# A fused attention and mixture-of-experts kernel: its first block's work shared out anew over four engines, and the first expert's weight pieces spread over the rounds

## The chip, the cores and the metric

The kernel runs on one core of a Trainium2 chip. The metric is the device time of one execution in microseconds, as the median of several runs. TensorE (PE), VectorE (DVE), ScalarE (ACT), GpSimd (POOL) and SyncE (SP) each run their own instruction queue in order; semaphores tie them together.

## The reference, cut to what matters

4096 tokens of 256 numbers are normalised. Two things are added to the input: a linear attention in chunks of 64 with 16 heads, whose queries and keys are products of two features, and a mixture of 8 experts with top-p weights.

```python
x = L0_attn_x                               # (16, 256, 256)
xn = _layernorm(x, axis=-1)
# attention, per head of 16
q = (q @ fq1_w.T + fq1_b) * (q @ fq2_w.T + fq2_b)
k = (k @ fk1_w.T + fk1_b) * (k @ fk2_w.T + fk2_b)
# o = inter-chunk state + causal scores in a chunk, then rms norm, then @ wo.T
# experts
probs = softmax(x @ router_w.T); w = top_p(probs, 0.9)
y = (silu(x @ gate_w[e].T) * (x @ up_w[e].T)) @ down_w[e].T
out = out + y * w[:, e:e + 1]
x = x + attn(xn) + ffn(xn)
```

## The kernel before

The work has two phases. The first takes the tokens in eight blocks of 512 (rounds 0 to 7 of the attention and the router), the second takes the experts in tiles of 256 gathered tokens. Every large product is made exact by splitting each operand into a high part (`..._hi`, rounded to the matmul type) and a low part (`..._lo`, the rest) and adding three products: this is `product`, lines 1200 to 1202. ScalarE makes nearly all high parts, VectorE or GpSimd the low ones.

The order on each engine is written out by hand. What the change touches:

- **The opening** (before round 0). SyncE loads block 0 of the input into `xa`, the small vectors `smalls`, the weights of queries and keys (`nat`, semaphore `natural`), then `wvr` and `wo` (lines 282 to 286). TensorE multiplies the identity 12 times (warming, line 1443), then makes four fused weights out of `nat` and `feat` (line 1449, order `fused_order`), with the transposes of block 0 (line 1208) behind the second. VectorE makes the statistics of the block (`norm_stats`), the four `feat` (line 1039), and the factors of the norm (`norm_refine`, lines 793 to 796). ScalarE applies the norm to the four tiles of `xna` (line 566), then copies the fused weights' high parts (`fused_hi`, line 680) and the high part of the transposed tokens (`front`, line 529). VectorE makes their low parts: `fused_lo` (line 1052) for the first two, `tokens_low` (`xT_lo`, line 801), then `fused_lo` for the other two, and then splits `wvr` and `wo` (lines 1065 to 1071). GpSimd builds the masks, and once `xstat_ok` is there, sets `idx_acc`, `idx_all` and `vz` to zero (lines 376 to 378).
- **The first projections** of a block (`project`) wait for `xlo_ok` (both `xT_lo`) and one `fused_ok` each. `q` and `k` of the half (lines 814 and 821) then let TensorE go on to `values_logits`.
- **The round** of VectorE: masked scores (line 829), softmax of the router (835 to 843), the choice of experts (`choose`, 852 to 864: `c_gt`, `c_eq`, `cum`, `sel`, `wgt`), the state `kv` (925), the next block's statistics, and `slots` (871 to 900).
- **The round** of GpSimd: low parts of the normed outputs (`on_lo`, line 383), the residual (`yout`, line 421), low parts of the squares (`sq_lo`, 427) and of the next block's tokens (413).
- **The first expert's weights** are 3072 columns, in `PIECES` = 8 pieces of `PW` = 384 columns. SyncE loads them behind the opening (line 297), ScalarE makes their high parts in round 0 (line 585), and GpSimd their low parts (line 390), all eight after round 0's share of GpSimd. The opening tile of the expert phase waits for all eight (`wsplit`).

Of the kernel before, what the change touches and what calls it, by code (L numbers as in the profile page):

```python
# [24 lines left out]
P = 128  # L25
NT = 4096
D = 256
# [62 lines left out]
def build(nc, x, wqk_nat, small, wvr, wo, wffn, out):  # L90
    ctx = ExitStack()
    with ctx:
# [112 lines left out]
        def sb2(name, shape, dt=F32):  # L205
# [49 lines left out]
                 "gathered xg_free ghi_ok glo_ok gu_ps silu_ok h_free hhi_ok hlo_ok y_ps ya_ok yd_ok "  # L255
                 "wt_ok scattered_a scattered_b pool_gate dve_gate pe_gate act_gate whi_ok "
                 "first_slots first_low first_right first_ps first_in rest_right")
# [6 lines left out]
         gathered, xg_free, ghi_ok, glo_ok, gu_ps, silu_ok, h_free, hhi_ok, hlo_ok, y_ps, ya_ok, yd_ok,  # L264
         wt_ok, scattered_a, scattered_b, pool_gate, dve_gate, pe_gate, act_gate, whi_ok,
         first_slots, first_low, first_right, first_ps, first_in, rest_right) = [sems[n] for n in names.split()]
# [14 lines left out]
        def _(sp):  # L281
            sp.dma_start(xa[:, :, :], x_blk[0]).then_inc(x_in, DMA)
            sp.dma_start(smalls[:, :], small).then_inc(small_in, DMA)
            sp.dma_start(nat, wqk_nat).then_inc(natural, DMA)
            sp.dma_start(wvr_raw, wvr).then_inc(vo_in, DMA)
            sp.dma_start(wo_raw, wo).then_inc(vo_in, DMA)
# [3 lines left out]

            sp.wait_ge(xn_ok, 1)
            tokens_out(0)
# [43 lines left out]
        def _(pool):  # L336
# [24 lines left out]
            g.tensor_scalar(head_mean[:, :], head_mask[:, :, :].rearrange("p h d -> p (h d)"), 1.0 / DK, None,  # L361
                            ALU.mult).then_inc(masks, 1)
            g.memset(ones_bf[:, :], 1.0)
            g.memset(eps[:, :], RMS_EPS)
# [20 lines left out]

            def first_low_piece(piece):

                pool.wait_ge(whi_ok, piece + 1)
                cols = slice(piece * PW, (piece + 1) * PW)
                g.tensor_tensor(w_lo[0][:, cols], w_raw[:, cols], w_hi[0][:, cols].bitcast(F32),  # L390
                                ALU.subtract).then_inc(wsplit, 1)
# [37 lines left out]

            squares_low(0, 0)  # L430
            tokens_low(1)
            squares_low(0, 1)
            for piece in range(PIECES):
                first_low_piece(piece)
            with pool.Fori(0, NBLK - 2) as s:
                outputs_low(s, 0)
                outputs_low(s, 1)
                add_residual(s, 0)
                add_residual(s, 1)
                squares_low(s + 1, 0)  # L440
                tokens_low(s + 2)
                squares_low(s + 1, 1)
# [59 lines left out]
        def _(act):  # L502
# [56 lines left out]
            def norm_apply(s, first=False):  # L559

                act.wait_ge(xstat_ok, s + 1)
                if not first:
                    act.wait_ge(table_in, DMA * s)
                    act.wait_ge(xt_ps, KC * s)
                for t in range(TT):
                    last = a.activation(xna[:, t, :], xa[:, t, :], ACT.Identity, bias=nmr_x[:, t:t + 1],
                                        scale=rstd_x[:, t:t + 1])
                last.then_inc(xn_ok, 1)

# [203 lines left out]
        def _(dve):  # L773
# [259 lines left out]
            chain = Chain(dve, dve_step, None)  # L1033
            norm_stats(0, chain)

            dve.wait_ge(small_in, DMA)
            dve.wait_ge(masks, 1)
            for f, bank in fused_order:
                v.tensor_tensor(feat[:, f, :].rearrange("p (h d) -> p h d", h=HH), head_mask[:, :, :],
                                smalls[:, f * DK:(f + 1) * DK].unsqueeze(1).to_broadcast([P, HH, DK]),  # L1040
                                ALU.mult).then_inc(feat_ok, 1)
            norm_refine(0, chain)
            for par in range(2):
# [12 lines left out]
            fused_lo(0)  # L1056
            fused_lo(1)
            for c in range(KC):
                tokens_low(0, c, S)
            fused_lo(2)  # L1060
            fused_lo(3)
# [133 lines left out]
        def _(pe):  # L1195
# [8 lines left out]
            def transposes(s, c, banks=xt_banks):  # L1204

                pe.wait_ge(xn_ok, s + 1)
                for t in range(TT):
                    last = nc.tensor.transpose(banks[c][:, t * P:(t + 1) * P], xna[:, t, c * P:(c + 1) * P], ident[:, :])
                last.then_inc(xt_ps, 1)

            def project(bank, f, half, tokens_of=None):
# [233 lines left out]
            for i, (f, bank) in enumerate(fused_order):  # L1445
                pe.wait_ge(feat_ok, i + 1)
                for kc in range(KC):
                    for hc in range(2):
                        last = mm(bank[:, kc * D + hc * P:kc * D + hc * P + P], nat[:, f // 2, hc, kc * P:(kc + 1) * P],
                                  feat[:, f, :], start=True, stop=True)  # L1450
                last.then_inc(fused_ps, 1)
                if i == 1:
                    for c in range(KC):
                        transposes(0, c, S)
            pe.wait_ge(fused_ps, 4)
# [134 lines left out]
```

## Time and profile before

| | before |
|---|---|
| median of 3 runs | 728.93 us (727.97 to 729.03) |
| the profiled execution | 728.76 us |
| its span | 726.9 us |
| TensorE busy | 699.5 us, 96% |
| VectorE, ScalarE, GpSimd busy | 68%, 58%, 49% |
| TensorE's share of the chain that ended last | 90% |
| granted TensorE clock, mean | 0.989 |

The span is that of the instructions; the execution's own time has 1.9 us around it. A busy share is a mean over stages: where the chain is TensorE's, the idle time of another engine costs nothing. Times in the timeline are microseconds from the span's start. A group in a list or timeline is named by line, engine, operation and tiles; "[0.65 <-ACT xna L566]" says that the engine stood idle for 0.65 us before it and what released it. PEld is TensorE's weight load.

### The profile page before, as it was taken

What the parts mean: (1) busy time and instruction counts of PE and PEld (TensorE: products, weight loads), DVE (VectorE), ACT (ScalarE), POOL (GpSimd) and SP (SyncE); (2) the same over time, 40 slices, a digit from 0 to 9 for tenths busy, and PEclk for the clock granted to TensorE, in tenths of its full rate; (3) what the DMA queues carried; (4) which work ended last, traced back from release to release, by engine and by line L of the source; (5) the groups of instructions that cost most, each with busy time, mean ns of one, the idle gap of its engine ahead of it and who ended that gap; (6) DMA issues with size and microseconds to landing.
All of it is one profiled execution on the core that took longest, in us unless ns stands there. A gap on an engine that the chain in (4) does not pass through costs nothing.

```text
span 726.9 us, 19061 instructions
## 1 busy us (share of the span) xinstructions
PE 699.5 (96%) x6664; PEld 653.3 (90%) x6665; DVE 493.7 (68%) x1135; ACT 421.7 (58%) x999; POOL 354.1 (49%) x297
## 2 busy tenths in 40 slices
PE   8989999999999988999999999999999999999992
PEld 7768888888888867999999999999999999999992
DVE  5798898988988876656557557556656656657551
ACT  4756667666666626556556556556545556556551
POOL 3073331423334334555655565555656565556652
PEclk9999999999999989999999999999999999999997
DMA  4412130312214221635535445434534535533342
GB/s 147 146 31 60 60 116 12 105 58 59 82 34 134 56 73 36 157 65 108 105 59 118 89 64 120 88 62 104 103 59 102 102 64 104 102 66 59 59 59 28
DMA packets 51290, 59.13 MB, mean 81 GB/s; under 512 B 9280, under 2 KB 47680, under 8 KB 51264
## 3 DMA queue, kind: packets, MB, share of 16 engines
q0 software_dynamic: 19200, 26.64, 22.4%
q1 hardware_dynamic: 32064, 32.16, 14.9%
q8 instruction: 14, 0.23, 0.1%
q14 instruction: 12, 0.10, 0.0%
HBM read 37.15 MB, written 21.63 MB: 81 GB/s over the span
## 4 chain that ended last, share of the span: by engine, by line
PE 90%; DVE 5%; issue 2%; ACT 1%; DMA 0%; POOL 0%; DVEq 0%; ACTq 0%; POOLq 0%
PE A L1200 12%; PE A L1201 11%; PE A L1202 11%; PE ring L1200 10%; PE ring L1201 10%; PE ring L1202 10%; PE ring L1275 4%; PE ring L1248 3%; PE S L1200 3%; PE S L1202 3%; PE S L1201 3%; PE A L1472 3%; PE S L1248 1%; PE ring L1258 1%; PE A L1342 1%
## 5 line engine op out<-in xcount | busy, mean ns | idle before, releaser
L469 POOL DMA_INDIRECT out<-ybuf,s_idx x98 | 158.5, 1617 | 77.7 <-DVE ybuf L1112 60.6
L459 POOL DMA_INDIRECT xg<-gather_table,g_idx x98 | 98.8, 1008 | 107.7 <-ACT g_idx L710 92.4
L1138 DVE TENSOR_TENSOR h_lo<-h,h_hi 128x256 fp32r<-128x256 f32 x196 | 83.4, 425 | 81.6 <-ACT h_hi L742 81.5
L742 ACT ACTIVATE h_hi<-h 128x256 fp32r<-128x256 f32 x196 | 81.9, 418 | 65.5 <-DVE h L1134 62.6
L1200 PE MATMUL ring<-w_hi,h_hi 128*128 128x256 f32 x392 | 114.0, 291 | 1.6 <-DVE h_lo L1138 1.4
L1200 PE MATMUL A<-gT_hi,w_hi 128*128 128x256 f32 x392 | 109.4, 279 | 0.3 <-DVE gT_lo L1100 0.3
L1201 PE MATMUL ring<-w_lo,h_hi 128*128 128x256 f32 x392 | 109.3, 279 | 0.0
L1202 PE MATMUL ring<-w_hi,h_lo 128*128 128x256 f32 x392 | 109.3, 279 | 0.0
L1201 PE MATMUL A<-gT_lo,w_hi 128*128 128x256 f32 x392 | 109.1, 278 | 0.0
L1202 PE MATMUL A<-gT_hi,w_lo 128*128 128x256 f32 x392 | 109.1, 278 | 0.0
L1200 PEld LDWEIGHTS ring<-w_hi,h_hi 128*128 128x128 f32 x392 | 73.7, 188 | 2.6 <-DVE h_lo L1138 2.2
L1200 PEld LDWEIGHTS A<-gT_hi,w_hi 128*128 128x128 f32 x392 | 73.8, 188 | 0.7 <-issue 0.5
L1201 PEld LDWEIGHTS ring<-w_lo,h_hi 128*128 128x128 f32 x392 | 73.9, 189 | 0.0
L1201 PEld LDWEIGHTS A<-gT_lo,w_hi 128*128 128x128 f32 x392 | 73.7, 188 | 0.1
L1202 PEld LDWEIGHTS ring<-w_hi,h_lo 128*128 128x128 f32 x392 | 73.7, 188 | 0.0
L1202 PEld LDWEIGHTS A<-gT_hi,w_lo 128*128 128x128 f32 x392 | 73.6, 188 | 0.0
L736 ACT ACTIVATE sg<-A 128x256 f32<-128x256 f32 x98 | 37.7, 384 | 40.5 <-PE A L1202 36.1
L718 ACT ACTIVATE ybuf<-ring,w_tok 128x256 f32<-128x256 f32 x49 | 23.3, 475 | 65.1 <-PE ring L1202 65.1
L1134 DVE TENSOR_TENSOR h<-sg,A 128x256 f32<-128x256 f32 x98 | 41.1, 420 | 29.3 <-ACT sg L736 26.7
L421 POOL TENSOR_TENSOR yout<-yout,xr 128x512 f32<-128x512 f32 x14 | 18.2, 1303 | 76.0 <-ACT yout L607 76.0
L1202 PE MATMUL S<-gT_hi,w_lo 128*128 128x256 f32 x196 | 54.7, 279 | 0.0
L1200 PE MATMUL S<-gT_hi,w_hi 128*128 128x256 f32 x196 | 54.6, 278 | 0.0
(257 smaller groups left out, 1995.4 us busy)
## 6 DMA issues: line engine op xcount, KB each, us to landing
w_raw<-wffn SPq DMA_DIRECT2D x72, 192.0 KB
xa<-x SPq DMA_DIRECT2D x8, 512.0 KB, 4.6
gather_table<-xna SPq DMA_DIRECT2D x8, 512.0 KB, 3.1
xr<-x SPq DMA_DIRECT2D x8, 512.0 KB, 4.4
out<-yout SPq DMA_DIRECT2D x8, 512.0 KB, 3.2
out<-ybuf,s_idx POOLq DMA_INDIRECT x100, 3.9
xg<-gather_table,g_idx POOLq DMA_INDIRECT x98
w_raw<-wqk_nat SPq DMA_DIRECT2D x1, 512.0 KB, 4.8
```

The costliest lines, as they stand in the source:

```text
L459: pool.indirect_dma_start(out=xg[:, sub, :], out_offset=None, in_=table, in_offset=bass.IndirectOffsetOnAxis(ap=g_idx[:, sub:sub + 1], axi ...
L469: pool.indirect_dma_start(out=out, out_offset=bass.IndirectOffsetOnAxis(ap=s_idx[:, sub:sub + 1], axis=0), in_=ybuf[:, sub, :], in_offset= ...
L718: a.activation(ybuf[:, 0, :], O[0][:, 0:D], ACT.Copy, scale=w_tok[:, bass.ds(c, 1)]).then_inc(ya_ok, 1)
L736: a.activation(sg[:, ic, :], bank_gu(ic)[:, 0:FT], ACT.Silu).then_inc(silu_ok, 1)
L742: a.activation(h_hi[:, ic, :], h[:, ic, :], ACT.Copy).then_inc(hhi_ok, 1)
L1134: v.tensor_tensor(h[:, ic, :], sg[:, ic, :], bank_gu(ic)[:, FT:2 * FT], ALU.mult).then_inc(h_free, 1)
L1138: v.tensor_tensor(h_lo[:, ic, :], h[:, ic, :], h_hi[:, ic, :].bitcast(F32), ALU.subtract).then_inc(hlo_ok, 1)
L1200: mm(out_ap, l_hi, r_hi, start=(k == 0), stop=False)
L1201: mm(out_ap, l_hi, r_lo, start=False, stop=False)
L1202: return mm(out_ap, l_lo, r_hi, start=False, stop=(k == n - 1))
L1248: last = mm(bank[:, n * 2 * P:(n + 1) * 2 * P], k[rows, half, tok], qz[rows, half, :, tok], start=True, stop=True, tile_position=(32 * g, 0))
L1275: last = mm(O[half][32 * g:32 * g + 32, t * P:(t + 1) * P], w, s_sb[:, (PAIRS * quad + g) % NS, n, :], start=False, stop=True, skip_group_ ...
```

## The change

In the opening, VectorE finishes the factors of the norm first and applies the norm to two of the four tiles of `xna` itself, ScalarE to the other two; the transposes go tile by tile as these come. The four `feat` are made on GpSimd, right behind the masks. The low part of the second fused weight is made behind the tokens' low parts instead of ahead of them. SyncE issues the loads of `wvr` and `wo` once `nat` has landed. Of the first expert's eight pieces, GpSimd takes two in round 0, between `sq_lo` of the first half and the low parts of block 1's tokens, and one in each of the six turns of its loop, between the low parts of the outputs and the residual.

```diff
@@ SyncE
             sp.dma_start(nat, wqk_nat).then_inc(natural, DMA)
+            sp.wait_ge(natural, DMA)
             sp.dma_start(wvr_raw, wvr).then_inc(vo_in, DMA)
             sp.dma_start(wo_raw, wo).then_inc(vo_in, DMA)
...
-            sp.wait_ge(xn_ok, 1)
+            sp.wait_ge(xn_act, TT // 2)
+            sp.wait_ge(xn_dve, TT // 2)
             tokens_out(0)
@@ GpSimd, behind head_mean
+            pool.wait_ge(small_in, DMA)
+            for f, bank in fused_order:
+                g.tensor_tensor(feat[:, f, :].rearrange("p (h d) -> p h d", h=HH), head_mask[:, :, :],
+                                smalls[:, f * DK:(f + 1) * DK].unsqueeze(1).to_broadcast([P, HH, DK]),
+                                ALU.mult).then_inc(feat_ok, 1)
...
-            def first_low_piece(piece):
-
-                pool.wait_ge(whi_ok, piece + 1)
-                cols = slice(piece * PW, (piece + 1) * PW)
+            def first_low_piece(c0):
+
+                pool.wait_ge(whi_ok, PIECES)
+                cols = bass.ds(c0, PW)
...
             squares_low(0, 0)
+            first_low_piece(0)
+            first_low_piece(PW)
             tokens_low(1)
             squares_low(0, 1)
-            for piece in range(PIECES):
-                first_low_piece(piece)
             with pool.Fori(0, NBLK - 2) as s:
                 outputs_low(s, 0)
                 outputs_low(s, 1)
+                first_low_piece(s * PW + 2 * PW)
                 add_residual(s, 0)
@@ ScalarE, norm_apply
-                for t in range(TT):
+                for t in range(TT // 2 if first else TT):
                     last = a.activation(xna[:, t, :], xa[:, t, :], ACT.Identity, bias=nmr_x[:, t:t + 1],
                                         scale=rstd_x[:, t:t + 1])
-                last.then_inc(xn_ok, 1)
+                    if first:
+                        last.then_inc(xn_act, 1)
+                if first:
+                    act.sem_inc(xn_ok, 1)
+                else:
+                    last.then_inc(xn_ok, 1)
@@ VectorE
             norm_stats(0, chain)
+            norm_refine(0, chain)
+            dve.wait_ge(xstat_ok, 1)
+            for t in range(TT // 2, TT):
+                v.scalar_tensor_tensor(xna[:, t, :], xa[:, t, :], rstd_x[:, t:t + 1],
+                                       nmr_x[:, t:t + 1].to_broadcast([P, D]), ALU.mult, ALU.add).then_inc(xn_dve, 1)
...
-            for f, bank in fused_order:
-                v.tensor_tensor(feat[:, f, :].rearrange("p (h d) -> p h d", h=HH), head_mask[:, :, :],
-                                smalls[:, f * DK:(f + 1) * DK].unsqueeze(1).to_broadcast([P, HH, DK]),
-                                ALU.mult).then_inc(feat_ok, 1)
-            norm_refine(0, chain)
...
             fused_lo(0)
-            fused_lo(1)
             for c in range(KC):
                 tokens_low(0, c, S)
+            fused_lo(1)
             fused_lo(2)
             fused_lo(3)
@@ TensorE
+            def first_transposes():
+
+                for t in (0, TT // 2, 1, TT // 2 + 1):
+                    if t < TT // 2:
+                        pe.wait_ge(xn_act, t + 1)
+                    else:
+                        pe.wait_ge(xn_dve, t - TT // 2 + 1)
+                    for c in range(KC):
+                        last = nc.tensor.transpose(S[c][:, t * P:(t + 1) * P], xna[:, t, c * P:(c + 1) * P], ident[:, :])
+                        if t == TT // 2 + 1:
+                            last.then_inc(xt_ps, 1)
...
                 if i == 1:
-                    for c in range(KC):
-                        transposes(0, c, S)
+                    first_transposes()
```

## Rows read from the trace of the kernel before

**Rows 1.** Busy time by window; length, PE, PEld, DVE, ACT, POOL, clock, DMA share, GB/s

```profile
46.13:54.14 8.01, 6.54 (x40) 5.43 (x38) 6.92 (x11) 4.39 (x8) 7.27 (x8) 1.00 0.00 0
79.33:85.60 6.27, 6.27 (x40) 5.51 (x38) 4.41 (x9) 4.39 (x8) 0.00 (x0) 1.00 0.00 0
54.14:85.60 31.46, 31.46 (x362) 26.30 (x361) 27.33 (x61) 21.32 (x42) 10.24 (x8) 1.00 0.23 69
```

**Rows 2.** TensorE's waits, round 0; us in total, times, longest

```profile
PE A L1200 <- DVE q L814: 1.5, 1, 1.5
PE ring L1258 <- DVE s_sb L829: 0.5, 1, 0.5
```

**Rows 3.** Timeline, opening; start, us, engine, line, operation, tiles, count

```profile
6.49 0.90 DVE L1039 TENSOR_TENSOR feat<-head_mask,smalls 128x128 f32<-128x128 f32 x4
...
7.19 2.17 PEld L1449 LDWEIGHTS A<-feat,w_raw 128*128 128x128 f32 x16
...
8.08 2.07 ACT L566 ACTIVATE xna<-xa,nmr_x,rstd_x 128x256 f32<-128x256 f32 x4 [1.03 <-DVE nmr_x L796]
...
8.85 1.81 POOL L378 MEMSET vz<- 128x2048 f32 x1
...
10.21 1.09 PE L1208 MATMUL S<-ident,xna 128*128 128x128 f32 x8 [0.65 <-ACT xna L566]
...
10.67 1.29 DVE L1052 TENSOR_TENSOR wqk_lo<-A,wqk_hi 128x512 fp32r<-128x512 f32 x2 [2.42 <-ACT wqk_hi L680]
...
11.02 1.07 ACT L529 ACTIVATE xT_hi<-S 128x512 fp32r<-128x512 f32 x2
...
11.87 1.28 DVE L801 TENSOR_TENSOR xT_lo<-S,xT_hi 128x512 fp32r<-128x512 f32 x2
...
17.10 0.75 DVE L814 SCALAR_TENSOR_TENSOR q<-A,smalls,t2q 128x512 f32<-128x512 f32 x1
...
19.06 0.28 PE L1200 MATMUL A<-wvr_hi,xT_hi 128*128 128x264 f32 x1
```

**Rows 4.** Timeline, round 0, VectorE and GpSimd

```profile
36.21 1.27 POOL L427 TENSOR_TENSOR sq_lo<-sq_raw,sq_hi 128x512 fp32r<-128x512 f32 x1 [25.55 <-ACT sq_raw L600]
...
36.93 0.83 DVE L859 TENSOR_TENSOR c_gt<-c_gt,pr 128x256 f32<-128x256 f32 x1
...
38.25 0.18 DVE L861 TENSOR_SCALAR sel<-cum 128x32 bf16<-128x32 f32 x1
...
38.44 0.42 DVE L925 TENSOR_TENSOR kv<-A,head_mask 128x256 f32<-128x256 f32 x1
```

**Rows 5.** Timeline, ends of rounds 0 and 1

```profile
45.14 8.26 POOL L390 TENSOR_TENSOR w_lo<-w_raw,w_hi 128x384 fp32r<-128x384 f32 x8
...
45.25 0.96 DVE L885 CAST slot_lo<-lo_i 128x64 bf16<-128x64 int32 x1
...
78.87 0.20 DVE L885 CAST slot_lo<-lo_i 128x64 bf16<-128x64 int32 x1
```

**Rows 6.** Timeline, round 1, VectorE, GpSimd and TensorE

```profile
55.23 2.54 POOL L383 TENSOR_TENSOR on_lo<-on,on_hi 128x512 fp32r<-128x512 f32 x2 [1.83 <-ACT on_hi L523]
...
57.83 0.19 DVE L836 TENSOR_TENSOR ls<-lg,mx 128x32 f32<-128x32 f32 x1
...
58.50 0.75 DVE L814 SCALAR_TENSOR_TENSOR q<-A,smalls,t2q 128x512 f32<-128x512 f32 x1 [0.48 <-PE A L1202]
...
66.15 0.42 DVE L857 TENSOR_TENSOR c_gt<-c_gt,c_eq 128x256 f32<-128x256 f32 x1
...
66.36 1.35 POOL L421 TENSOR_TENSOR yout<-yout,xr 128x512 f32<-128x512 f32 x1 [8.60 <-ACT yout L607]
...
66.97 1.22 DVE L829 TENSOR_TENSOR s_sb<-S,causal 128x1024 f32<-128x1024 f32 x1 [0.40 <-PE ring L1248]
...
71.52 1.22 DVE L829 TENSOR_TENSOR s_sb<-ring,causal 128x1024 f32<-128x1024 f32 x1
...
73.26 0.69 PE L1258 MATMUL ring<-q,kv 128*128 128x128 f32 x4
```

More of the change, by code:

```diff
@@ L255, in build @@
                  "gathered xg_free ghi_ok glo_ok gu_ps silu_ok h_free hhi_ok hlo_ok y_ps ya_ok yd_ok "
-                 "wt_ok scattered_a scattered_b pool_gate dve_gate pe_gate act_gate whi_ok "
+                 "wt_ok scattered_a scattered_b pool_gate dve_gate pe_gate act_gate whi_ok xn_act xn_dve "
                  "first_slots first_low first_right first_ps first_in rest_right")
@@ L264, in build @@
          gathered, xg_free, ghi_ok, glo_ok, gu_ps, silu_ok, h_free, hhi_ok, hlo_ok, y_ps, ya_ok, yd_ok,
-         wt_ok, scattered_a, scattered_b, pool_gate, dve_gate, pe_gate, act_gate, whi_ok,
+         wt_ok, scattered_a, scattered_b, pool_gate, dve_gate, pe_gate, act_gate, whi_ok, xn_act, xn_dve,
          first_slots, first_low, first_right, first_ps, first_in, rest_right) = [sems[n] for n in names.split()]
```

## The prediction

> **What bounds the kernel now.** I read the page first: TensorE is busy for nearly all of the span and carries nearly all of the chain that ended last, so only time in which TensorE stands still before or between its products can be won. Next I read busy time by windows. Round 1, from its first score product to that of round 2, has TensorE busy for 31.46 of 31.46 us: nothing that the other engines do there is late [rows 1]. The end of round 0 is different: from the second mean-squares product to the first scores of the next round it takes 8.01 us, and the same 40 matmuls take 6.27 us a round later [rows 1]. TensorE's waits say what for: 1.5 us for `q` of VectorE, and 0.5 us for masked scores a little earlier; all of this is in round 0 [rows 2]. In the opening its transposes stood 0.65 us for `xna` of ScalarE [rows 3]. The timeline then shows each of these places. All that the change touches lies in the first 54 us and in one recurring place of rounds 1 to 6; the expert stage is as before.
>
> **The opening.** TensorE works through its warming products and then the first two fused products without a gap; their weight loads run from 7.19 to 9.36 us [rows 3]. The new transposes can't start before 9.36; the old ones started at 10.21, since they waited for all four `xna` tiles of ScalarE (8.08 to 10.15) [rows 3]. The gap is 0.85 us.
> - `xna` split: four ScalarE tiles take 2.07 us, 0.52 each [rows 3], so two started at 8.08 end at about 9.1. VectorE's two are of a form that the trace lacks (three operands, all in SBUF, 128x256); the nearest is the two-operand 128x256 at 0.42 [rows 6]. Two end at about 8.9. Both are ready before 9.36, and the last chunk has until about 10.1, as the eight transposes take 1.09 [rows 3].
> - `feat` moved to GpSimd: four VectorE products, 0.90 us [rows 3], leave VectorE. GpSimd's nearest rows are 1.03 for 128x384 (8.26 / 8) and 1.27 for 128x512 [rows 4, 5], so 0.3 to 0.5 each for 128x128, some 1.7 in all. `smalls` had landed when VectorE used it at 6.49, so even from there the first is done by 7.0, ahead of 7.19, and the second by 7.5, ahead of its use at about 8.3. I cost it at nothing; the cover is the warming products, without which it would be on the path. The iotas and memsets behind it on GpSimd move by the same 1.7 us and nobody waits for them so early.
> - The order: ScalarE had `xna`, two `wqk_hi`, two `xT_hi` (11.02), and VectorE two `wqk_lo` (10.67, 1.29), then two `xT_lo` (11.87, 1.28) until 13.15 [rows 3]. Now ScalarE copies the first `wqk_hi` from about 9.1, the second from 9.6 (when the product is done) to 10.2, and `xT_hi` from 10.45, when the transposes are done (9.36 + 1.09). `xT_lo` follows the first `xT_hi` (some 0.6 of the 1.07) at 11.05 and two take 1.28: 12.33, against 13.15. Gain 0.82 us. The second `wqk_lo`, now behind them, ends at about 13.0, while the first projection keeps TensorE until about 13.9: covered. The third and fourth end near 14.2, before they did, so VectorE's weight splits and `q` are 0.1 to 0.3 earlier than 17.10 [rows 3]. The four projections ran from 0.2 behind `xT_lo` (13.15) to 19.06, 5.7 us or 1.4 each [rows 3]; now they end at about 18.2, and `q` (0.75 long) is there by 17.8, so it doesn't bound. Bounds of this term: a gain of 0.95 if the split starts early, and 0 if VectorE's `xna` tiles stand behind GpSimd's memsets until 10.66 [rows 3].
> - SyncE waits for `natural` before it issues `wvr` and `wo`. Behind that wait stand those two issues and then the tokens' store and the load of block 1. The projection products read `natural` from 7.19, so the wait is over by then, and SyncE has until 9.1, when `xna` is complete, for the two issues. `wvr` and `wo` are wanted at about 14.2, 7 us later. Cost 0; if they came later still, `q` and `k` would wait for VectorE's splits.
>
> What GpSimd's memsets do to VectorE's `xna` tiles no row shows. The Trainium skill ("SBUF — State Buffer", "SBUF: two separate sides") says that a VectorE operation with two SBUF inputs waits only against a GpSimd operation that reads SBUF; by that a memset costs nothing and the term is 0.82, without it the term may be 0.
>
> **Two pieces of the first expert's weights in round 0.** GpSimd ran eight of them in a row from 45.14, 8.26 us [rows 5]. Two now come right behind the first `sq_lo`. In the trace VectorE's 128x256 product took 0.83 there, 0.42 more than alone, until `sq_lo` (36.21 to 37.48) let it go at 37.34 (its end less 0.42) [rows 4, 6]. So in round 0: that product ends near 37.76, a piece starts, VectorE's reduce isn't held, and `sel`, which started at 38.25 [rows 4], waits for the end of the piece. In times of before, the piece runs from about 37.7 to 38.7 and lets VectorE go about 0.14 before its recorded end, as `sq_lo` did: `sel` from 38.56 rather than 38.25. `kv` (38.44) and the masked scores behind it, for which TensorE already waits 0.5 us [rows 2, 4], come 0.31 later. Cost 0.31 us, on the path. Bounds: 0 if `sel` gets in first; 1.3 if `wgt`, right behind `sel`, also waits for the second piece (one more, 0.98 to 1.03). I take 0.31, since `sel` and `wgt` have no wait between them. Behind the pieces on GpSimd stand the low parts of block 1's tokens, for which TensorE doesn't wait now [rows 2]; the pieces are done at about 39.7, when `kv` (38.44) has only just let the last transposes of that block go, so their high parts aren't there sooner.
>
> **The six others leave the end of round 0.** There each small VectorE operation of the slots waited for one piece: the cast took 0.96 against 0.20 a round later [rows 5], three others likewise, so `q` came late. With the pieces gone this end should look as in round 1: 6.27 instead of 8.01, gain 1.74 us [rows 1]. There TensorE doesn't wait for `q` at all, so the projections are next to bound. Bounds: 1.48 to 1.74.
>
> **One piece in each of rounds 1 to 6**, behind `on_lo`, which ends at 57.77. It delays `ls` (57.83) to about 58.6, and `q` (58.50, after 0.48 idle) to about 58.75 [rows 6]. VectorE carries 0.25 us on, and has 0.40 idle before the masked scores at 66.97 [rows 6]. Even beyond that, those that end at 72.74 are wanted at 73.26 [rows 6]. Cost 0; bounds 0 and, see the slow rival, 0.5 to 1.0 a round. The next load of weights starts after round 6, when all pieces are done, as it did.
>
> **Sum.** -0.82 + 0.31 - 1.74 = -2.25 us. The profiled execution took 728.76 (span 726.9 and 1.9 around it), 0.17 under the median 728.93. By it 726.5; by the median, which is what is compared, 726.7. A measurement tells a change from none at about 0.2%, 1.46 us: the line is 727.47.
>
> **Rivals.**
> 1. The opening gives nothing, or the pieces of round 0 cost all they can. For: the form of VectorE's `xna` isn't in the trace, and memsets run until 10.66 [rows 3]; small operations did each wait for a piece [rows 5]. Against: TensorE needs the last chunk only at 10.1, and `sel` and `wgt` follow each other. Result: -1.43 without the opening, -1.26 with 1.3 in round 0, -0.44 with both: 727.5 to 728.5, within 0.2%. Chance 0.20.
> 2. The pieces of rounds 1 to 6 cost, slower than before. Place: VectorE's last `c_gt` sum starts at 66.15, GpSimd's `yout` sum at 66.36 [rows 6]. If the piece sets VectorE back by over 0.21 us more than ScalarE, which releases `yout`, the order turns and `c_gt` waits some 1.2 us. Of that 0.40 - 0.25 and 0.52 are absorbed, and 0.5 stays per round; `sel` and the products behind may add one more such wait up to 1.0. It ends slower by over 1.46 us only from 0.62 a round on. With 0.65: 728.93 - 2.25 + 3.9 = 730.6. With 0.2 to 0.6 a round: 727.9 to 730.3. Against: ScalarE is late by the same `q`, so the order holds. Chance 0.12, 0.07 of it slower by over 0.2%.
> 3. The change doesn't do what it says: the end of round 0 stays late, as ScalarE's second `rstd_o` or the last `sq_lo` hold `q` too, and only 0.7 of the 1.74 is won: 727.7. Against: round 1 has the same waits and 6.27. Chance 0.05.
> 4. More than forecast: no cost in round 0 and the opening at 0.95: -2.69, 726.2. Inside the forecast's case.
>
> **How the numbers follow.** The forecast 726.7, from 726.0 to 727.4, has 0.63. The range reaches from 726.0 to 728.8, with rival 1, rival 3 and the mild part of rival 2. Faster by over 0.2%: 0.63 and a little of rivals 1 and 3, 0.67. Within 0.2%: 0.25. Slower: 0.08.
>
> **What the new profile would show.** Transposes at about 9.4 and the first projection at about 12.5: the opening right; transposes after 10.6: VectorE's tiles were held. `sel` in round 0 0.9 rather than 0.18 long or so, and TensorE's wait for masked scores near 0.8: the collision. No wait of TensorE for `q` at the end of round 0, and this stretch 6.27: the main term. TensorE busy for 31.46 of 31.46 us in rounds 1 to 6: no cost of single pieces; if these rounds are longer, rival 2 is true and the forecast wrong.

## The result and the profile after

The changed kernel takes 724.51 us (median of 4, 723.81 to 724.97), the kernel before 728.87: a ratio of 0.9939, 95% interval 0.9924 to 0.9954. It is 4.4 us faster, where 2.25 were forecast, and it lies under the range. The profiled execution took 724.55 us, its span is 722.8, 4.1 under that of before.

The page of the changed kernel (busy time, share and instructions of each engine) differs little from the table shown before:

```profile
PE 697.9 (97%) x6664; PEld 652.7 (90%) x6665; DVE 495.6 (69%) x1133; ACT 420.5 (58%) x997; POOL 355.3 (49%) x301
```

TensorE is busy 1.6 us less and the span is 4.1 us shorter. Some of the gain is thus TensorE time itself, which time won from waits can't give. I come back to it.

Three stretches by window, columns as in [rows 1]. The first runs from the second mean-squares product of round 0 to the first scores of round 1, like the 8.01 us of [rows 1]. The second has the same end and starts earlier, at the first earlier-chunk product of round 0's second half; it took 14.09 us before. The third is round 1.

```profile
44.86:51.13 6.27, 6.27 (x39) 5.50 (x37) 4.09 (x9) 4.38 (x8) 0.00 (x0) 1.00 0.00 1
38.77:51.13 12.36, 12.36 (x128) 10.64 (x128) 9.75 (x27) 7.92 (x15) 3.37 (x3) 1.00 0.16 44
51.13:82.59 31.46, 31.46 (x361) 26.30 (x360) 27.82 (x61) 21.31 (x42) 11.22 (x9) 1.00 0.24 69
```

TensorE has no idle time in any of them. The stretch that took 8.01 us takes 6.27, as was forecast, and round 1 is 31.46 long with a piece of weights in it (GpSimd 11.22 us busy against 10.24 in [rows 1]). Its waits in the first 54 us, behind the one before the warming products:

```profile
PE ring L1273 <- DVE s_sb L842: 1.1, 1, 1.1
PE A L1221 <- DVE kv L938: 0.6, 1, 0.6
PE ring L1283 <- DVE s_sb L842: 0.5, 1, 0.5
PE A L1213 <- DVE xT_lo L814: 0.3, 1, 0.3
```

The wait for `q` of [rows 2] is gone. The wait for masked scores is 0.5 still. The one for `kv` is 0.6; without the two pieces in round 0 it is 0.4 (e2), so this is where the pieces reach TensorE.

The opening, to be read against [rows 3]:

```profile
4.65 1.69 POOL L367 TENSOR_TENSOR feat<-head_mask,smalls 128x128 f32<-128x128 f32 x4 [0.48 <-DMA smalls<-small]
...
7.03 1.87 PEld L1474 LDWEIGHTS A<-feat,w_raw 128*128 128x128 f32 x16
...
7.86 0.88 DVE L1051 SCALAR_TENSOR_TENSOR xna<-xa,rstd_x,nmr_x 128x256 f32<-128x256 f32 x2
...
7.86 1.09 ACT L574 ACTIVATE xna<-xa,nmr_x,rstd_x 128x256 f32<-128x256 f32 x2 [0.82 <-DVE nmr_x L809]
...
8.63 1.81 POOL L385 MEMSET vz<- 128x2048 f32 x1
...
8.81 0.91 PEld L1232 LDWEIGHTS S<-ident,xna 128*128 128x128 f32 x8
...
9.89 1.08 ACT L537 ACTIVATE xT_hi<-S 128x512 fp32r<-128x512 f32 x2
...
10.52 1.29 DVE L814 TENSOR_TENSOR xT_lo<-S,xT_hi 128x512 fp32r<-128x512 f32 x2 [0.36 <-ACT xT_hi L537]
...
12.02 0.19 PEld L1213 LDWEIGHTS A<-xT_hi,wqk_hi 128*128 128x128 f32 x1 [0.47 <-DVE xT_lo L814]
```

GpSimd's four `feat` took 1.69 us, and the first fused product was never held. VectorE's two `xna` tiles, the form that the trace of before lacked, took 0.88 us together while GpSimd's memsets ran: they didn't wait. This is what the Trainium skill says ("SBUF — State Buffer", "SBUF: two separate sides"): two SBUF inputs wait only against a GpSimd operation that reads SBUF. The transposes start at 8.81 instead of 10.21, the first projection at 12.02 instead of 13.36.

Part of this is TensorE's own pace. Its weight loads in 7 to 8 us (PEld, the count in brackets), before, changed, and in e8, which has the changed opening too:

```profile
7.00:8.00 1.00, 1.00 (x7) 1.00 0.24 92
7.00:8.00 1.00, 1.00 (x10) 1.00 0.33 34
7.00:8.00 1.00, 1.00 (x7) 1.00 0.37 70
```

In every trace the loads of the warming and fused products first follow one another at 0.21 us and from some moment on at 0.11, while the clock column shows 1.00 on both sides. I call this the change of pace. It comes at 7.8 us before, at 6.8 in the changed kernel, at 7.9 in e8, and between 5.7 and 8.0 over the fourteen traces. In two traces of one and the same kernel it came at 6.8 and 7.0 (changed, e11), in two of another at 6.5 and 6.2 (e3, e12).

The places of the pieces in rounds 0 and 1, to be read against [rows 4, 6]:

```profile
34.71 1.27 POOL L434 TENSOR_TENSOR sq_lo<-sq_raw,sq_hi 128x512 fp32r<-128x512 f32 x1 [24.27 <-ACT sq_raw L613]
...
35.16 1.09 DVE L872 TENSOR_TENSOR c_gt<-c_gt,pr 128x256 f32<-128x256 f32 x1
...
35.93 2.18 POOL L397 TENSOR_TENSOR w_lo<-w_raw,w_hi 128x384 fp32r<-128x384 f32 x2
...
36.74 0.41 DVE L874 TENSOR_SCALAR sel<-cum 128x32 bf16<-128x32 f32 x1
...
54.73 1.01 POOL L397 TENSOR_TENSOR w_lo<-w_raw,w_hi  x1
...
54.82 0.96 DVE L849 TENSOR_TENSOR ls<-lg,mx 128x32 f32<-128x32 f32 x1
...
55.71 0.74 DVE L827 SCALAR_TENSOR_TENSOR q<-A,smalls,t2q 128x512 f32<-128x512 f32 x1
```

`sel` took 0.41 instead of 0.18: it waited 0.23 us for the first of the two pieces, which ended at 37.11. `ls` took 0.96 instead of 0.19, and `q` started 0.89 behind `ls` instead of 0.67, without idle time before it.

**The same path cut at five points.** Every kernel of this study was profiled. The points are starts of TensorE's first projection, of its first earlier-chunk product in round 0's second half, and of its first score product in round 1, then `q` of round 7 on VectorE and the end of the span. The table gives the length of each part in us, and how long TensorE's granted clock was halved in round 7 (1.2 instead of 2.4 GHz; read from windows of 0.5 us).

| kernel | opening | round 0 | its end | rounds 1 to 6 | rest | half clock |
|---|---|---|---|---|---|---|
| before | 13.36 | 26.69 | 14.09 | 193.32 | 479.44 | 6.8 |
| changed | 12.02 | 26.75 | 12.36 | 193.33 | 478.34 | 3.4 |
| e1, pieces only | 13.36 | 26.91 | 12.35 | 193.32 | 479.26 | 6.8 |
| e2, opening only | 12.21 | 26.52 | 14.07 | 193.32 | 479.68 | 6.8 |
| e3, six wide pieces | 11.83 | 26.53 | 12.34 | 193.33 | 477.97 | 3.4 |
| e4, `xna` on ScalarE | 12.75 | 26.75 | 12.36 | 193.33 | 478.81 | 3.4 |
| e5, `feat` on VectorE | 12.26 | 26.75 | 12.35 | 193.69 | 479.55 | 3.4 |
| e6, old order of low parts | 12.20 | 26.75 | 12.36 | 193.32 | 478.07 | 3.4 |
| e7, no wait for `natural` | 12.19 | 26.75 | 12.36 | 193.32 | 477.98 | 3.4 |
| e8, TensorE kept busy | 12.53 | 26.76 | 12.35 | 193.33 | 479.83 | 0, then 3.4 |
| e9, before, padded | 13.48 | 26.53 | 14.08 | 193.33 | 479.18 | 3.4 |
| e10, changed, padded | 11.76 | 26.75 | 12.37 | 193.33 | 477.99 | 3.4 |
| e11, changed again | 12.11 | 26.76 | 12.36 | 193.32 | 478.05 | 3.4 |
| e12, six wide again | 11.81 | 26.52 | 12.37 | 193.33 | 477.97 | 3.4 |

Changed less before: -1.34 + 0.06 - 1.73 + 0.01 - 1.10 = -4.10 us.

### The profile page after: what moved, and what is told of

The parts are those of the page before. It is cut to its first block, busy times and chain, and to the rows that moved or that the text cites. A ratio compares the mean times of both kernels' runs of the same rounds, so it can differ in the third digit from the quotient of the medians.

```text
span 722.8 us, 19069 instructions
## 1 busy us (share of the span) xinstructions
PE 697.9 (97%) x6664; PEld 652.7 (90%) x6665; DVE 495.6 (69%) x1133; ACT 420.5 (58%) x997; POOL 355.3 (49%) x301
## 4 chain that ended last, share of the span: by engine, by line
PE 91%; DVE 4%; ACT 1%; issue 1%; DMA 0%; POOL 0%; DVEq 0%; ACTq 0%; POOLq 0%
PE A L1213 12%; PE A L1215 11%; PE A L1214 11%; PE ring L1213 10%; PE ring L1214 10%; PE ring L1215 10%; PE ring L1300 4%; PE ring L1273 3%; PE S L1213 3%; PE S L1215 3%; PE S L1214 3%; PE A L1496 3%; PE ring L1283 1%; PE S L1273 1%; PE A L1367 1%
## 5 line engine op out<-in xcount | busy, mean ns | idle before, releaser
L1215 PE MATMUL ring<-gT_hi,w_lo 128*128 128x256 f32 x196 | 54.6, 278 | 0.0
```

Source lines behind the costliest of these rows:

```text
L1215: return mm(out_ap, l_lo, r_hi, start=False, stop=(k == n - 1))
```

## The experiments

**Theory 1: the parts add.** The opening and the pieces each win what they win alone, and none gives back the other's. The rival: the end of round 0 waits for `q` anyway, so a faster opening is lost there unless the pieces move too.

**e1: the pieces alone**, in the kernel before.

```diff
...
             squares_low(0, 0)
+            first_low_piece(0)
+            first_low_piece(PW)
             tokens_low(1)
             squares_low(0, 1)
-            for piece in range(PIECES):
-                first_low_piece(piece)
...
+                first_low_piece(s * PW + 2 * PW)
```

> The kernel before with the pieces alone: two in round 0, one a turn in rounds 1 to 6; the opening is the old one. Theory 1 (the parts add): up to round 7 it wins 1.74 us at the end of round 0 and loses 0.48 us to the two pieces in round 0, 1.26 in all, so 727.6 us if TensorE's stretch at half clock in round 7 is as long as before (6.8 us), and about 726.8 if it is as short as in the changed kernel (3.4 us). Rounds 1 to 6 stay at 31.46 us each. Rival (the pieces carry nearly all of the change): under 725.5.

727.52 us (11 runs) against 729.17: ratio 0.9978 (0.9969 to 0.9987). TensorE's waits in round 0 and its end:

```profile
PE ring L1249 <- DVE s_sb L830: 1.1, 1, 1.1
PE ring L1259 <- DVE s_sb L830: 0.5, 1, 0.5
PE A L1209 <- DVE kv L926: 0.3, 1, 0.3
PE A L1343 <- ACT k_tok L595: 0.3, 1, 0.3
```

The wait for `q` of [rows 2] is gone, and the end of round 0 is 1.74 us shorter (12.35 against 14.09). Round 0 is 0.22 longer, less than the 0.48 expected. Up to round 7 the pieces alone win 1.52 us of the changed kernel's 3.00, so they don't carry the whole change.

**e2: the opening alone**, in the changed kernel.

```diff
...
             squares_low(0, 0)
-            first_low_piece(0)
-            first_low_piece(PW)
             tokens_low(1)
             squares_low(0, 1)
+            for piece in range(PIECES):
+                first_low_piece(piece)
...
-                first_low_piece(s * PW + 2 * PW)
```

> The changed kernel with the eight pieces back in a row behind round 0's work of GpSimd; the new opening stays. Theory 1: 1.34 us from the opening and 0.43 us from q in round 0, which no longer starts late, 1.77 in all: 727.1 us, or about 726.2 with a short stretch at half clock in round 7. The end of round 0 takes 8.0 us again. Rival (the opening's gain is given back at the end of round 0, where TensorE waits for q anyway): 728.5 to 728.9.

726.61 us (6 runs) against 729.17: ratio 0.9967 (0.9955 to 0.9979). The end of round 0 is 14.07 long again, with the wait back:

```profile
PE A L1212 <- DVE q L826: 1.4, 1, 1.4
```

The opening's gain wasn't given back there: all of the chain that makes `q` late had moved with it. The rival falls. In the table the two halves are each seen where they belong. Up to round 7, e1 wins 1.52 us and e2 1.34, together 2.86 of the 3.00; e2's opening ended 0.19 later than the changed kernel's, with its change of pace at 7.2 us, and with that put equal they add within 0.05. Round 0 is the surprise: 26.52 with the new opening and no pieces, 26.75 with pieces, so the pieces cost 0.23; but 26.69 in the kernel before, 0.17 more than in e2. I had no term for these 0.17.

**e3 and e12: none in round 0, six pieces of 512 columns** in rounds 1 to 6, in the changed kernel.

```diff
-                cols = bass.ds(c0, PW)
+                cols = bass.ds(c0, WE // 6)
...
-            first_low_piece(0)
-            first_low_piece(PW)
...
-                first_low_piece(s * PW + 2 * PW)
+                first_low_piece(s * (WE // 6))
...
+            pool.sem_inc(wsplit, PIECES - 6)
             add_zeros()
```

> The changed kernel with six pieces of 512 columns, one a turn in rounds 1 to 6, and none in round 0. Theory 1: the collision of round 0 is gone, 0.48 us at most, and a piece of 1.3 us delays VectorE by about 0.5 us, which its idle time and the slack of 0.5 us ahead of TensorE take: 724.0 us, rounds 1 to 6 at 31.46 us. Rival (a wider piece exceeds the slack): rounds 1 to 6 above 31.5 us each and 724.5 to 727.

> The version with six pieces of 512 columns once more, beside the changed kernel. Theory 1: 0.2 us under it, as the two pieces of round 0 cost 0.23 us and the wider ones nothing. Rival: no difference or slower, as a wider piece reaches into the slack of rounds 1 to 6.

e3: 724.16 us against 729.17, ratio 0.9947 (0.9933 to 0.996). e12: 724.29 against 728.91, 0.9948 (0.9934 to 0.9961), beside the changed kernel at 724.30 (e11, 0.9941, 0.9928 to 0.9955). VectorE in e3, round 0 and round 1:

```profile
36.56 0.18 DVE L873 TENSOR_SCALAR sel<-cum 128x32 bf16<-128x32 f32 x1
...
54.39 1.24 DVE L848 TENSOR_TENSOR ls<-lg,mx 128x32 f32<-128x32 f32 x1
```

`sel` is 0.18 long again and round 0 0.23 us shorter, in both traces. `ls` waits for the wide piece, 1.24 us, and rounds 1 to 6 still take 193.33: the slack holds. The 0.23 us are in the trace of both; the times can't tell the two kernels apart, so this version isn't shown to be faster.

**e4: all of `xna` on ScalarE**, in the changed kernel; the transposes still go tile by tile.

```diff
...
-                for t in range(TT // 2 if first else TT):
+                for t in range(TT):
...
-            for t in range(TT // 2, TT):
-                v.scalar_tensor_tensor(xna[:, t, :], xa[:, t, :], rstd_x[:, t:t + 1],
-                                       nmr_x[:, t:t + 1].to_broadcast([P, D]), ALU.mult, ALU.add).then_inc(xn_dve, 1)
```

> The changed kernel with all four xna tiles on ScalarE again, everything else as changed. Theory 1: ScalarE is free for the copies about 1.0 us later, the first projection starts at about 13.0 instead of 12.05, 725.5 us. Rival (the split of xna brings nothing, since the transposes wait for the fused products anyway): within 0.2 us of the changed kernel at the first projection.

725.89 us (4 runs) against 729.17, ratio 0.9962 (0.9946 to 0.9977). ScalarE, and the first projection's weight load:

```profile
7.86 2.08 ACT L573 ACTIVATE xna<-xa,nmr_x,rstd_x 128x256 f32<-128x256 f32 x4 [0.82 <-DVE nmr_x L808]
...
9.84 1.05 ACT L692 ACTIVATE wqk_hi<-A 128x512 fp32r<-128x512 f32 x2
...
10.79 1.07 ACT L536 ACTIVATE xT_hi<-S 128x512 fp32r<-128x512 f32 x2
...
12.75 0.19 PEld L1208 LDWEIGHTS A<-xT_hi,wqk_hi 128*128 128x128 f32 x1 [0.65 <-DVE xT_lo L813]
```

The first projection starts at 12.75, 0.73 behind that of the changed kernel. Here ScalarE is the one that bounds: `xT_hi` stands behind `xna` and two `wqk_hi`, at 10.79 instead of 9.89, without idle time of ScalarE from `xna` on. How much the split of `xna` is worth hangs on TensorE's pace: e4 has its change of pace at 8.0 us, and e8, with the split and the change of pace at 7.9, starts the first projection at 12.53, only 0.22 ahead of e4. With the change of pace at 6.2 (e10) the split opening reaches 11.76, 1.0 ahead of it.

**e5, e6, e7: the other parts of the opening, each undone alone** in the changed kernel: `feat` back on VectorE (ahead of `norm_refine`), the second fused low part back ahead of the tokens', SyncE's wait removed.

```diff
@@ e6
             fused_lo(0)
+            fused_lo(1)
             for c in range(KC):
                 tokens_low(0, c, S)
-            fused_lo(1)
@@ e7
-            sp.wait_ge(natural, DMA)
```

> The changed kernel with the four feat products on VectorE again, between the statistics and the factors of the norm. Theory 1: the factors come 0.22 us later, ScalarE reaches the copies 0.2 us later, and the first projection starts about 5.2 us after the first fused product instead of 4.99; TensorE's first fused product itself isn't held. Rival (the products ran late because of feat): the first fused product starts over 0.3 us later.

> The changed kernel with the second fused weight's low part ahead of the tokens' low parts again. Theory 1: VectorE had 0.36 us idle ahead of the tokens' low parts, a low part takes 0.6, so the first projection starts 0.2 to 0.25 us later, about 5.2 us after the first fused product. Rival (the order is most of the gain, 0.6 us): 5.6 us after it.

> The changed kernel without SyncE's wait for the weights of queries and keys. Theory 1: the warming products end when they did, the weights land 0.3 us or so later but still ahead of 7.0 us; no change beyond 0.1 us from the first fused product to the first projection. Rival (the earlier landing is what lets the fused products start at 7.03 instead of 7.19): first fused product at 7.2 or later.

One execution each: 726.28, 724.48 and 724.35 us. In all three the first fused weight load is at 7.19, and the first projection 5.07, 5.01 and 5.00 us behind it; in the changed kernel (7.03 and 12.02) it is 4.99. Counted from the first transpose, it is 3.21 us in all four, so undoing any of the three cost nothing in these traces: I had expected 0.2 for the first two. The start at 7.03 or 7.19 isn't SyncE's doing either; it follows the change of pace, and kernels with the changed opening lie between 6.71 and 7.19.

But these three traces had the change of pace at 7.2 to 7.3 us, and the warming products, which ended at about 7.3, cover `feat` and the weights. With an early change of pace they don't. In e1, with the old opening and the change of pace at 5.7, the first fused load stood still for the weights:

```profile
7.05 1.53 PEld L1450 LDWEIGHTS A<-feat,w_raw 128*128 128x128 f32 x13 [0.48 <-DMA w_raw<-wqk_nat]
```

It started at 7.05 there and at 6.98 in e9 (change of pace at 6.1), but at 6.73 and 6.71 in e10 and e12, which have the changed opening (6.2 in both). So `feat` on GpSimd and SyncE's wait together are worth some 0.3 us at that place in such an execution; which of the two does it, no run shows.

The single time of e5 is 1.8 us over the others, and its trace has 0.37 in rounds 1 to 6 and over 1.4 behind them where the edit does nothing; it isn't evidence on `feat`.

**Theory 2: TensorE's halved clock in round 7.** The granted clock (third number group, behind the count) in windows of 2 us, and TensorE's two idle times near it. Before:

```profile
264.00:266.00 2.00, 0.90 (x12) 0.50 1.02 314
266.00:268.00 2.00, 1.78 (x16) 0.50 0.26 102
268.00:270.00 2.00, 2.00 (x32) 0.50 0.00 0
270.00:272.00 2.00, 2.00 (x36) 0.84 0.00 0
...
263.28 0.48 PE L1248 MATMUL ring<-qz,k 32*128 32x256 f32 x2 [1.97 <-DVE s_sb L829]
...
266.22 1.01 PE L1258 MATMUL ring<-q,kv 128*128 128x128 f32 x3 [1.32 <-DVE s_sb L829]
```

Changed:

```profile
262.00:264.00 2.00, 1.21 (x8) 0.71 0.91 332
264.00:266.00 2.00, 2.00 (x33) 0.50 0.00 0
266.00:268.00 2.00, 2.00 (x38) 0.94 0.00 0
...
260.30 0.48 PE L1273 MATMUL ring<-qz,k 32*128 32x256 f32 x2 [1.97 <-DVE s_sb L842]
...
262.79 1.21 PE L1283 MATMUL ring<-q,kv 128*128 128x128 f32 x4 [1.34 <-DVE s_sb L842]
```

In both, TensorE stands still for 2.0 us, then for 1.3 us shortly after (waits for masked scores). It runs at half clock, 1.2 GHz, for 6.8 us before and for 3.4 us after the change. The clock falls at 263.8 us before, between the two idle times, and at 262.8 in the changed kernel, behind both. If this idle time brings the stretch about, products that fill it should remove the stretch and its cost.

**e8: TensorE kept busy in round 7**, in the changed kernel. The 13 products added write a bank that nobody reads.

```diff
                 first_list(last_idx_bank)
+                pe.wait_ge(y_ok, 2 * s + 2)
+                for _ in range(8):
+                    mm(A[3][:, 0:P], ident[:, :], ident[:, :], start=True, stop=True)
                 scores(s, 3)
+                for _ in range(5):
+                    mm(A[3][:, 0:P], ident[:, :], ident[:, :], start=True, stop=True)
                 values(s, 2)
```

> The changed kernel with 13 products of the identity put where TensorE stands still in round 7: 8 ahead of the last scores, 5 behind them; the results go to a bank that nobody reads. Theory 2 (the stretch at half clock in round 7 follows from the idle time of 2.0 and 1.3 us just before, and costs 0.9 us where it is 3.4 us long and 1.8 us where it is 6.8 us long): no stretch below full clock between 255 and 275 us, and 723.5 us. Rival (the stretch doesn't hang on that idle time, or VectorE bounds there anyway): the stretch stays, or goes without any gain, 724.5 us or more.

725.86 us (6 runs, 725.04 to 727.89) against 728.67, ratio 0.9964 (0.9951 to 0.9977): no gain. By window, TensorE in e8:

```profile
255.00:261.00 6.00, 5.90 (x82) 1.00 0.18 58
261.00:267.00 6.00, 5.97 (x100) 1.00 0.53 167
280.00:281.00 1.00, 0.76 (x6) 0.99 0.00 0
281.00:282.00 1.00, 1.00 (x7) 0.50 0.00 0
283.00:284.00 1.00, 1.00 (x7) 0.50 0.00 0
284.00:285.00 1.00, 1.00 (x9) 0.80 0.00 0
```

And its waits from 240 to 300 us, the first two:

```profile
PE ring L1213 <- DVE h_lo L1151: 1.5, 3, 0.6
PE S L1213 <- DVE on_lo L928: 1.1, 1, 1.1
```

The stretch between 255 and 275 us is gone, as theory 2 says. But a new wait of 1.1 us for `on_lo` of VectorE has come, and a stretch at half clock of 3.4 us now stands at 281, where TensorE has work all the time (1.00 of 1.00 us in its windows). So the idle time does bring about the stretch where it stood, as far as this one trace shows, and the time of it wasn't won: another came later. From `q` of round 7 to ScalarE's first scaled output `ybuf` it takes 42.50 us in e8, more than in any other trace. The second half of theory 2, that 723.5 us would follow, is wrong.

What the length of the stretch costs can still be read. The time from `q` of round 7 to ScalarE's first scaled output `ybuf` is 41.90 to 41.96 us in the three kernels with 6.8 us at half clock, and 40.74 to 41.28 in the ten others with 3.4 there: about 1.0 us. Kernels with identical work there (e2 and the changed one) differ so, thus it isn't the code of that place.

The traces show what goes with the length. In the three with 6.8 us, nearly all of the second idle time (1.2 to 1.3 us of it) lies behind the fall of the clock; in the ten with 3.4 us, at most 0.3. And in twelve of the thirteen the fall comes 256.0 us behind the change of pace in the opening; in e9 it comes later. So the length goes with how two things lie to each other: the arrival of the work, 3.0 us earlier in the changed kernel, and the moment of the fall, which wandered with the change of pace. The kernel before and e9 differ in the second alone. They arrive alike, `q` of round 7 at 247.46 and 247.42; the clock falls at 263.8 and 265.5, and the stretch is 6.8 and 3.4 us long. This is read from the traces; no run was made to test it. The Trainium skill ("TensorE: Matmul & The Clock Gate", "What's actually happening") says that where the clock changes varies from run to run of one kernel; the two lengths for one code agree with that.

Single executions agree in the main. Of the 36 of the kernel before beside the experiments, 10 have a mean granted clock of 0.991 or more and a median of 728.0 us, 26 have less and a median of 729.1. Of 9 of the changed one, 6 are of the first kind (724.1) and 3 of the second (725.0). In other kernels the mean clock tells less: e12 has an execution of 725.27 us at 0.994, e1 one of 727.07 at 0.989 and one of 727.22 at 0.991.

**Theory 3: the late `q` of round 0.** Before, `q` started at 26.92, 13.56 us behind the first projection, 0.4 us after its product was done. In each kernel with the new opening it is 13.14 or 13.15, in e1 13.57. Either it is where `q` stands in VectorE's stream of instructions, or something in the times of the old opening. e9 adds two memsets to VectorE in the kernel before, e10 one in the changed kernel.

```diff
+            v.memset(pr[:, :, :], 0.0)
+            v.memset(cum[:, :, :], 0.0)
             v.memset(mx[:, :], 0.0).then_inc(y_ok, 2)
```

> The kernel before with two small memsets more on VectorE, behind its weight splits; nothing waits for them. Theory 3 (q of round 0 started 0.43 us late because of where it stands in VectorE's instruction stream): the 0.43 us are gone, q starts 13.1 us after the first projection instead of 13.56. Rival (it hangs on the times of the old opening, not on the position): still 13.5 or more.

> The changed kernel with one small memset more on VectorE, behind its weight splits. Theory 3: with the stream about as long as before the change, the 0.43 us may come back, q of round 0 at 13.56 us after the first projection. Rival: 13.14 as in the changed kernel.

One execution each: 728.39 and 723.93 us. `q` of round 0 in e9:

```profile
26.63 0.75 DVE L814 SCALAR_TENSOR_TENSOR q<-A,smalls,t2q 128x512 f32<-128x512 f32 x1 [0.55 <-PE A L1204]
```

It starts 13.15 us behind the first projection (13.48), with 0.55 us idle before it, where the kernel before had 0.97. Two instructions that do nothing for it took the 0.42 away, under the old opening's times: it hangs on the stream. It isn't the change of pace: e1 and the kernel before had that at 5.7 and 7.8 us, and both the late `q`. In e10 it stays at 13.15, so one memset didn't bring it back. What it is in the stream stays open; no row shows a fetch or a stall. Round 0 is 26.53 long in e9, as in e2: this is the missing 0.17. Of the 0.42, 0.26 are lost again, as the product `c_gt` then comes earlier to a GpSimd operation that it has to wait for (1.09 us long in the changed kernel, 0.83 in [rows 4]).

**e11: the changed kernel again.**

> The changed kernel once more, beside the version with six wide pieces. Theory 1: 724.5 us, and single executions in two groups about 1 us apart, by the length of the stretch at half clock in round 7 (mean clock 0.991 or 0.989). Rival (one group, the stretch isn't what separates executions): times that don't go with the mean clock.

724.30 us (5 runs): 724.30, 723.76 and 723.90 at a mean clock of 0.991 or 0.992, 724.99 and 724.91 at 0.988. Two groups, as expected.

## Why the prediction was wrong

The direction was right, and so were the places that the forecast had terms for; the size was half, as a term was mis-sized and two places had none. Against the trace, -4.10 us came where -2.25 were forecast. Of the 1.85 us between them, 1.10 lie behind `q` of round 7, 0.52 in the opening, 0.17 in `q` of round 0 and 0.08 in the pieces of round 0; the other two terms were off by 0.01 each, the other way. By the steps of the forecast:

- **Opening, forecast -0.82, measured -1.34: mis-sized.** The step that failed is the one that takes the fused loads' end at 9.36 us for fixed, and so puts the transposes there. They started at 8.81. All behind that step was right: from the first transpose to the first projection I had 9.36 to 12.54, 3.18 us, and it is 3.20 or 3.21 in the eight traces with `xna` split whose transposes start at 8.63 or later. In the two others, at 8.51 and 8.54, it is 3.25 and 3.27: there the chain of ScalarE (`xna`, `wqk_hi`, `xT_hi`, without idle time) bounds. The 9.36 came from a trace with a late change of pace; the changed kernel's trace had it 1.0 us earlier, so the fused loads took 1.87 us from 7.03 and not 2.17 from 7.19. e8 had it as late as the kernel before: transposes at 9.33, first projection at 12.53, a gain of 0.83. The other 0.5 us are thus chance in the changed kernel's trace, of a kind that the new opening lets through and the old one doesn't: there ScalarE's four `xna` bound, and the first projection was at 13.36, 13.36 and 13.48 with the change of pace at 7.8, 5.7 and 6.1. Over the ten traces with `xna` split, the gain on 13.36 is 0.8 to 1.6 us. The low part's new place, `feat` and SyncE's wait, to which I gave a part of the gain or no cost, changed nothing where the change of pace was late (e5, e6, e7).
- **The pieces in round 0, forecast +0.31, measured +0.23**, by e2 and e3 against the changed kernel. The mechanism is that of the text: `sel` waits for one piece, `wgt` behind it doesn't wait.
- **`q` of round 0, no term, measured -0.17.** [Rows 2] show the wait for `q` at the end of round 0, but I never asked why `q` inside round 0 came 0.4 us after its product. e9 and e2 show that these 0.42 us go when VectorE's stream changes, and that 0.17 of them reach TensorE.
- **The end of round 0, forecast -1.74, measured -1.73.** e1 shows the same -1.74 alone.
- **Rounds 1 to 6, forecast 0, measured 0.01**; with `ls` late by 0.77 and even by 1.05 (e3) nothing reaches TensorE. Rival 2, the slow one, didn't come.
- **The rest of the kernel, forecast 0 by saying that the expert stage is as before, measured -1.10.** This is the step that failed most. The code is as before, but TensorE's half-clock stretch in round 7 was 3.4 us long instead of 6.8, worth 1.0 us by the thirteen traces with idle time there. I looked at the granted clock only in the page's mean, and gave the place no term. That the stretch was short in this trace is in part the 3.0 us by which the work arrives earlier, and in part luck. In the median the chance of arrival weighs less than in two traces: the kernel before has the short stretch in 10 of 36 executions, the changed one in 6 of 9, which makes 0.4 us (6/9 less 10/36 is 0.39, times 1.1). Within executions of one kind the change still brings 3.9 to 4.2 us, while the parts up to round 7 sum to 3.0. The remaining 1 us is not explained. The second `ybuf` follows the first after 10.2 us in five traces (before, e1, e5, e9, e12) and after 9.8 in the nine others; but e12 ends no later than e3, so I can't say that these 0.4 us reach the end. e8, e4 and e5 lose other tenths behind round 7. No run was made that tells these apart.

Of the rivals, the first (opening without gain) is refuted by the first projection at 12.02, the third by 12.36. The fourth, more than forecast, was on the right side, but had a floor of 726.2 since it held only better ends of my own terms, and none for what I hadn't looked at.

## What to carry to other kernels

- Low-priority work on GpSimd that reads SBUF belongs where VectorE works out of PSUM or idles, one piece at a time: `q`, out of `A` in PSUM, took 0.74 us at 50.22 in the kernel before, beside a piece, and 0.75 at 58.50, away from them. Eight pieces in a row cost TensorE 1.74 us through small VectorE operations that each waited for one; six of them one by one, beside 0.4 to 0.5 us of slack, cost nothing, and the two in round 0, without slack, 0.23.
- To shorten an opening, take the engine that carries a serial chain (here ScalarE: `xna`, `wqk_hi`, `xT_hi`) and share out its longest step. Then look at what bounds next, here TensorE's pace: a part that shows nothing in one trace (`feat`, a load's place) may be covered only because TensorE was slow in that trace. Compare openings from one instruction behind the change of pace, or over several traces.
- A term taken from one trace holds for that trace. The end of the fused loads and the length of the half-clock stretch moved from trace to trace without a cause in the code, by up to 0.8 us and by 3.4. A change early in a kernel moves every later arrival. Where TensorE falls to half clock after idle time, read the granted clock of that place in windows, and give that place a term of its own, about as wide as the stretch has cost in the trace; filling the idle time with products may only move it.

## What was not expected of the hardware

- TensorE's stretch at half clock in round 7 had one of two lengths, 3.4 or 6.8 us, in the thirteen traces with idle time there, and between the two executions differed by about 1.1 us. With the idle time filled (e8), one of 3.4 us came 18 us later.
- The spacing of TensorE's weight loads in the opening went from 0.21 to 0.11 us at a moment between 5.7 and 8.0 us that differed between traces of one kernel. In twelve of thirteen traces the fall of the clock in round 7 kept its distance to this moment, while the work arrived up to 3.5 us earlier or later.
- 0.42 us of delay of one VectorE operation came and went with two memsets elsewhere in its stream, with the same inputs ready.
- VectorE's held operations go on somewhat ahead of the recorded end of the GpSimd operation: `sel`, 0.41 long from 36.74 and 0.18 alone, went at 36.97, while the first piece is recorded until 37.11.
